# A fused attention and mixture-of-experts layer: the local attention values in 64x64 quarters of the array, in two parts around the second scores

## The edit

Each product of 128 keys by 64 columns becomes two products of 64 keys by 64 columns. The block of 64 keys by 64 queries that the causal mask sets to zero is left out, so half of the products stream 128 queries and half 64. Keys 0 to 63 and keys 64 to 127 are directed at different banks at any one time; in the first part ("crossed") keys 0 to 63 go to `ob[1]` and keys 64 to 127 to `ob[0]`, in the second the other way round. The first part stays between the transposes of window 3 and the second scores and takes windows 0 and 1, then 2 and 3; the second part comes after the second scores, ahead of the global values. The second part waits on a new semaphore `pv_crossed`, counted at the end of the first, and each pair of windows is preceded by a no-operation (`settle`). Windows 2 and 3 of the first part wait together for the copies of turns 1 and 2.

```diff
--- before.py
+++ after.py
@@ -1156,6 +1156,7 @@
             turn_evac = [[sem(f"turn{k}_evac{h}") for h in range(2)] for k in range(len(RUNS))]
             pv_done, o_evac = sem("pv_done"), sem("o_evac")
             out_done, out_read, mask_set = sem("out_done"), sem("out_read"), sem("mask_set")
+            pv_crossed = sem("pv_crossed")
             gd_ready, gathered, gw_ready = sem("gd_ready"), sem("gathered"), sem("gw_ready")
             vg_done, vg_saved, e2_ready, wc = sem("vg_done"), sem("vg_saved"), sem("e2_ready"), sem("wc")
             g_added, silu_ready = sem("g_added"), sem("silu_ready")
@@ -1268,21 +1269,37 @@
                                 if blk == 1:
                                     t.then_inc(s_done[w % 2], 1)
 
-                def values_local(b, g):
+                def values_local(b, g, crossed):
 
                     i, par = b * G + g, g % 2
-                    pe.wait_ge(a_evac, B * G * USES if isinstance(i, int) and i == B * G - 1 else (i + 2) * USES)
-                    if g == 0:
-                        wait(pe, out_read, b * 1)
-                    wait(pe, o_evac, i * 2)
-                    for w in range(W):
-                        wait_turned(pe, (0, 0, 1, 2)[w], i + 1)
-                        for p in range(2):
-                            for c in (2 * p, 2 * p + 1):
-                                r0 = HD * (c % 2)
-                                pe.matmul(ob[p][r0:r0 + HD, w * P:(w + 1) * P],
-                                          vv[par][:, w, HOME[c] * HD:(HOME[c] + 1) * HD],
-                                          pT[:, w, c, :], start=(w == 0), stop=False, skip_group_check=True)
+                    if crossed:
+                        pe.wait_ge(a_evac, B * G * USES if i == B * G - 1 else (i + 2) * USES)
+                        if g == 0:
+                            wait(pe, out_read, b * 1)
+                        wait(pe, o_evac, i * 2)
+                    else:
+
+                        pe.wait_ge(pv_crossed, (i + 1) * 2)
+                    for v in range(W // 2):
+                        if crossed:
+                            for k in ((0,), (1, 2))[v]:
+                                wait_turned(pe, k, i + 1)
+                        settle(pe)
+
+                        for half_rows in range(2):
+                            for k in range(2):
+                                w = 2 * v + (1 - k if half_rows else k)
+                                keys, p = slice(k * HP, (k + 1) * HP), (1 - k if crossed else k)
+                                m0 = HP if half_rows and w % 2 == 0 else 0
+                                m1 = HP if half_rows and w % 2 == 1 else P
+                                for c in (2 * p, 2 * p + 1):
+                                    r0 = HD * (c % 2)
+                                    t = pe.matmul(ob[p][r0:r0 + HD, w * P + m0:w * P + m1],
+                                                  vv[par][keys, w, HOME[c] * HD:(HOME[c] + 1) * HD],
+                                                  pT[keys, w, c, m0:m1], start=(crossed and v == 0 and not half_rows),
+                                                  stop=False, skip_group_check=True)
+                                if crossed and v == W // 2 - 1 and half_rows:
+                                    t.then_inc(pv_crossed, 1)
 
                 def values_global(b, g):
 
@@ -1361,9 +1378,10 @@
                     scores(b, g, 0)
                     if before_it:
                         turn(*before_it, 2)
-                        values_local(*before_it)
+                        values_local(*before_it, True)
                     scores(b, g, 1)
                     if before_it:
+                        values_local(*before_it, False)
                         values_global(*before_it)
                     if after_it:
                         project(*after_it, (0, 1, 2, 3))
@@ -1398,7 +1416,8 @@
                 for g in range(G):
                     step(B - 1, g, last=True)
                 turn(B - 1, G - 1, 2)
-                values_local(B - 1, G - 1)
+                for crossed in (True, False):
+                    values_local(B - 1, G - 1, crossed)
                 values_global(B - 1, G - 1)
                 last_output((G - 1,))
```

## The program it belongs to

```python
qw = q.reshape(B, H, nW, W, HD)                  # W = 128, HD = 64, nW = 4
ll = jnp.einsum('bhnqd,bhnkd->bhnqk', qw, kw) * scale
cm = jnp.tril(jnp.ones((W, W), bool))
ll = jnp.where(cm, ll, NEG).reshape(B, H, S, W)
...
lg = jnp.einsum('bhsd,bhgd->bhsg', q, kg) * scale
lg = jnp.where(gmask, lg, NEG)
attn = jax.nn.softmax(jnp.concatenate([ll, lg], axis=-1), axis=-1)
a_loc = attn[..., :W].reshape(B, H, nW, W, W)
o = jnp.einsum('bhnqk,bhnkd->bhnqd', a_loc, vw).reshape(B, H, S, HD)
o = o + jnp.einsum('bhsg,bhgd->bhsd', attn[..., W:], vg)
o = o.transpose(0, 2, 1, 3).reshape(B, S, H * HD)
return x + jnp.einsum('bse,ed->bsd', o, w_out)
# the layer: x + s * silu(ffn), s this output, ffn a routed and a shared feed-forward
```

## Baseline

| | |
|---|---|
| time, median of 3 runs (lowest, highest) | 748.18 us (746.4, 748.35) |
| profiled execution: own time, span | 748.35 us, 746.6 us |
| TensorE matmul, busy in the span | 708.7 us (95%) |
| TensorE weight load | 599.2 us (80%) |
| VectorE, ScalarE, GpSimd | 498.2, 420.8, 441.8 us |
| mean granted clock of TensorE | 0.987 of full speed |

### One profiled run, no edit

One profiled execution on the slowest core, in us unless ns is written; L12 is line 12 of the kernel. 1 busy time (PEld: TensorE's weight loads), 2 busy tenths in 40 slices (PEclk: granted clock), 3 DMA queues, 4 the chain that ended last, 5 costly groups with the idle time before them and its releaser, 6 DMA issues.

```text
span 746.6 us, 21748 instructions
## 1 busy us (share of the span) xinstructions
PE 708.7 (95%) x7746; PEld 599.2 (80%) x7746; DVE 498.2 (67%) x2087; ACT 420.8 (56%) x1460; POOL 441.8 (59%) x602
## 2 busy tenths in 40 slices
PE   2999999998899999799999999999999999999996
PEld 2888889887899998577887877877877887878865
DVE  5986776754444453387778678588588588587772
ACT  3232332233343433388769578598588588587692
POOL 4585555644513250078758758678587587587571
PEclk9999999999899999999999999999999999999998
DMA  7940000002134320100001001001001001010010
GB/s 189 287 131 22 23 29 29 29 28 65 47 97 137 104 83 20 33 12 20 2 13 41 17 16 38 12 13 39 13 12 38 13 16 34 13 34 16 13 48 15
DMA packets 44612, 34.37 MB, mean 46 GB/s; under 512 B 4704, under 2 KB 39520, under 8 KB 44512
## 3 DMA queue, kind: packets, MB, share of 16 engines
q1 hardware_dynamic: 39552, 23.48, 11.2%
q0 software_dynamic: 4096, 8.40, 4.0%
q10 hardware_dynamic: 864, 1.18, 0.6%
HBM read 20.98 MB, written 12.06 MB: 44 GB/s over the span
## 4 chain that ended last, share of the span: by engine, by line
PE 56%; DVE 2%; ACT 1%; issue 0%; POOL 0%; DVEq 0%
PE bank L1283 8%; PE bank L180 7%; PE bank L1321 7%; PE bank L1334 7%; PE bank L181 6%; PE bank L182 6%; PE bank L1265 5%; PE bank L1293 4%; PE bank L1259 4%; PE bank L1349 1%; DVE late L1457 1%; PE bank L1385 0%; ACT ex L1549 0%; DVE sm L1420 0%; DVE vv L1444 0%
## 5 line engine op out<-in xcount | busy, mean ns | idle before, releaser
L1549 ACT ACTIVATE ex<-sm,nmx 128x160 f32<-128x160 f32 x512 | 211.7, 425 | 7.8 <-DVE nmx L1420 7.8
L1628 POOL TENSOR_TENSOR prob<-ex,rec 128x512 f32<-128x512 f32 x128 | 132.9, 1039 | 99.2 <-DVE rec L1429 99.2
L1420 DVE CUSTOM_DVE_ANT_0 sm<-bank,maskb 128x160 f32<-128x160 f32 x512 | 133.3, 321 | 30.0 <-PE bank L1265 13.9
L1559 ACT ACTIVATE pT<-bank 128x512 f32<-128x512 f32 (+1 forms) x160 | 74.7, 509 | 101.4 <-PE bank L1321 101.4
L1549 ACT ACTIVATION_READ_ACCUMULATOR ex<-sm,nmx 128x1 f32 x512 | 101.3, 198 | 0.0
L632 ACT ACTIVATE sil<-bank 128x512 f32<-128x512 f32 x64 | 38.3, 598 | 110.4 <-PE bank L182 110.2
L348 POOL DMA_INDIRECT xg_dram<-xn_all,dest_all x64 | 65.2, 1018 | 29.9 <-issue 17.1
L1637 POOL DMA_INDIRECT g_st<-eo_dram,gd x64 | 62.6, 978 | 20.9 <-issue 13.3
L672 PEld LDWEIGHTS bank<-wsd,acts 128*128 128x128 f32 x512 | 66.4, 191 | 10.2 <-DVE acts L527 5.3
L527 DVE TENSOR_TENSOR acts<-sil,bank 128x512 f32<-128x512 f32 x64 | 43.5, 686 | 41.2 <-PE bank L182 34.0
L672 PE MATMUL bank<-wsd,acts 128*128 128x128 f32 x512 | 68.0, 276 | 2.9 <-DVE acts L527 2.9
(11 more groups left out here) (227 smaller groups left out, 1741.2 us busy)
## 6 DMA issues: line engine op xcount, KB each, us to landing
xg_dram<-zeros SPq DMA_DIRECT2D x1, 2560.0 KB, 10.8
xgr<-xg_dram SPq DMA_DIRECT2D x8, 320.0 KB, 3.5
eo_dram<-late SPq DMA_DIRECT2D x8, 320.0 KB, 2.8
wge<-in_L_ffn_rg SPq DMA_DIRECT2D x8, 256.0 KB, 3.7
wue<-in_L_ffn_ru SPq DMA_DIRECT2D x8, 256.0 KB, 3.8
wde<-in_L_ffn_rd SPq DMA_DIRECT2D x8, 256.0 KB, 2.9
xn_all<-in_L_attn_x SPq DMA_DIRECT2D x8, 128.0 KB, 3.5
xg_dram<-xn_all,dest_all POOLq DMA_INDIRECT x64
```

Source lines behind the costliest of these rows:

```text
L1420: t = dve.tensor_tensor_reduce(out=sm[w % 2][:, c0 + c, :], in0=o[:, c * KEYS:(c + 1) * KEYS], in1=maskb[:, w, :], scale=-1.0, scalar=BIG, ...
L1549: t = act.activation(ex[w % 2][:, c, :], sm[w % 2][:, c, :], ACT.Exp, bias=nmx[w % 2][:, c:c + 1], scale=-1.0, accum_out=ssum[w % 2][:, c: ...
L1559: act.activation(turned_to(k, h), turned_from(k, h), ACT.Copy).then_inc(turn_evac[k][h], 1)
L1628: t = pool.tensor_tensor(dst[:, w, :, :], ex[w % 2][:, :, k0:k1], rec[w % 2][:].unsqueeze(2).to_broadcast([P, HG, k1 - k0]), ALU.mult)
```

## Timing with the edit

New time over old: 1.0237, so slower.

The kernel takes 765.12 us (median; 764.12 to 767.29), against 747.65 us for the kernel before on the same chip. The ratio is 1.0237, 95% interval 1.0211 to 1.0263: 17.5 us slower.

The account below looks back on a forecast made before the run. TensorE was taken to bound the third stage; streaming saves about 0.3 us a step, but waiting for copies and transitions leave a net +0.6 us, times 32 = +19 us. Predicted 766 us, range 755 to 777.

Parts of the forecast that it names:

- quarters stream in less time: Local values, third stage: 64 smaller instructions take 1.4 to 1.55 us where 1.75 stood, a gain of about 0.3 us a step.
- the second pair of windows waits 0.85 us for the copies: First part: after windows 0 and 1 (0.36 us), windows 2 and 3 idle about 0.85 us for ScalarE's copies of window 3.
- the second scores and the second part end at +0.6 us: Second scores 509.5 to 510.5, second part 0.7 us; global values about 511.4 instead of 510.73: +0.6 us a step, +19 us.
- the terms for transitions: Around the second part: two more transitions of 0.1 to 0.15 us in each step.
- nothing behind absorbs it: Rest of the third stage: nothing behind has idle time to absorb the added 0.6 us a step.
- The other side, 738 us: Copies' wait shorter or given back by earlier second scores; streaming gain alone, about 738 us; chance of faster 0.06.
- the streaming gain: Local values: shorter streaming alone gains about 0.3 us in each of 32 steps.
- TensorE bounds the stage: Third stage, 326 to 737 us: TensorE waited only 2.6 us for other engines, so changes in its order count 32 times.

## Afterwards

### Why the prediction was right

The forecast was 766 us, in the range 755 to 777; the time is 765.12 us, 17.5 us over the kernel before.

**The main cause.** The change takes work out of the one place in TensorE's order where it was covering for two other engines, and puts half of it where nothing is covered. Between the first and the second scores of a step VectorE reads the score banks for 2 us (1.6 us of them are left when the local values start), and ScalarE copies window 3's transposed probabilities for 1.08 us. Before, 1.92 us of local values stood there and TensorE did not wait. After, 0.7 us stand there, TensorE waits some 0.88 us in each of 32 steps (28.5 us in all), and 0.80 us of local values come later. Four runs show it. The old products in the new order, nothing else changed, take 771.88 us, 24 us more than the kernel before. The changed kernel with a quarter of its local values moved back before the second scores takes 756.23 us, 8.9 us less than it. With the wait for the copies taken away (windows 2 and 3 multiplied with other data) it takes 760.76 us, only 4.4 us less, since TensorE then waits 26.2 us for VectorE instead. With VectorE's reads of windows 0 and 1 cut from 160 to 40 columns besides, it takes 749.53 us, 11.2 us less again, while the same cut in the kernel before leaves it at 748.49 us. No run shortens the reads and leaves the wait for the copies in place.

**Step: quarters stream in less time.** Right in size. Forecast 1.4 to 1.55 us a step where 1.75 stood; windows 0 and 1 and windows 2 and 3 of the first part take about 0.35 us each and the second part 0.80 us, 1.50 us in all with one transition. The quarters are not what saves it: with the masked half blocks computed again the same pieces take about 1.91 us, as much as the 1.92 us of the undivided products with their transition, and the kernel takes 773.92 us, 8.8 us more. All of the gain is the blocks left out, which the prediction's figures for one product (0.029 us for 128 queries and four quarters at once, 0.014 to 0.020 for 64) imply but do not say.

**Step: the second pair of windows waits 0.85 us for the copies.** The wait is there, but the agreement with the 0.88 us of the wait rows is partly luck. The forecast reckoned from starts: 1.23 us from the first pair to the second, less 0.36 us of work. By starts the second pair comes after 1.45 us, 0.22 us later than forecast: ScalarE's copies end 1.19 us after the first pair starts, and the second pair follows 0.26 us behind them. The row shows 0.88 us because the modelled end of the first pair lies 0.56 us after its start, not 0.35. The reason given was also half of it. The prediction took this wait as the only one there. VectorE's reads end 0.2 us before the second scores start, and where nothing else holds these they still start 0.1 us behind the reads, so instant copies would have let them start 0.1 us sooner.

**Step: the second scores and the second part end at +0.6 us.** Measured +0.52 us in the step shown, 3.48 us in place of 2.96, and +0.55 us on average. The forecast's own times, 511.4 against 510.73, give 0.67 us, or 21 us in 32 steps; it wrote 0.6 and 19. Two errors met here: the wait was 0.22 us longer, and the terms for transitions were too large by more than that. No transition shows between the first part and the second scores, where 0.13 us was reckoned. The second scores with what follows took 0.88 us, forecast 1.0: the products that come next are quarters like the scores, so the array keeps its tiling. In the kernel of the old products in two parts, where it has to change, the same scores took 522.14 - 521.11 = 1.03 us. The Trainium skill's page "TensorEngine Tiling (Array Packing)", section "Key Properties", says that a change of tiling mode drains TensorE; this case's traces fit that, with 0.15 us more for the scores here, 0.13 us of it between the last of them and the next product.

**Step: nothing behind absorbs it.** Right: the stretch accounts for 17.0 us of the 17.5 measured.

**The other side, 738 us.** The prediction's strongest way to a faster kernel was that the wait for the copies is short or given back, and the streaming gain stands alone. Its first half was mistaken, as the wait was neither short nor given back. Its second half, that a shorter stretch pays in full, fares no better as far as it was tested. With the copies' wait removed and VectorE's reads cut from 160 to 40 columns for windows 0 and 1, the time is 749.53 us, no faster than before, though the stretch from local to global values fell from 2.96 to 2.69 us on average, some 8 us in all. In that run TensorE still waits for VectorE's shortened reads (the second scores start 0.97 us after the local values, with 0.70 us of work between), and what was gained is lost behind the global values. There a loop through ScalarE's exponentials, VectorE's masks and key copies and TensorE's own projections holds the step at 11.31 us, as long as the old one. It was there before, one tenth of a microsecond below the surface. VectorE's copy of the keys, and TensorE's projection that needs it, in the kernel before:

```profile
503.27 0.68 DVE L1440 COPY kT<-bank 128x512 f32<-128x512 f32 x1
```
```profile
504.08 0.39 PE L180 MATMUL bank<-wv,hTs 128*128 128x256 f32 x1
```

The copy ends at 503.95, the projection starts at 504.08, in a step of 11.33 us. That TensorE bounds the stage was thus true by 0.1 us, and a forecast of a gain from TensorE's busy time would probably have failed here even without the two waits. That this loop is what holds that run is read from its trace; no run here shortens the loop itself, and none takes both waits away in full.

The Trainium skill says in the same page, section "PSUM Bottleneck", that after a speedup by tiling the copies out of PSUM may become the limit. The traces here agree in part: ScalarE's 1.08 us of copies and VectorE's 2 us of reads stayed as they were while TensorE's work beside them shrank from 1.92 to 0.7 us. Most of that, 0.80 us, is work moved to another place and not work made faster.

### What to carry to other kernels

A busy engine's work may be cheap or dear by its place: before moving or shortening a piece, ask which other engines' work runs beside it and what comes next in order, and compare when both end (here 1.92 us of local values ended 0.32 us after the reads; 0.7 us would have ended long ahead of them). A wait in the profile names only the releaser that came last; look for the next one behind it before giving its whole length as the gain, since here removing 28.5 us of waits gave 4.4 us. A wait that the modelled end of a matmul covers is in no row of waits; it shows in the distance from the releaser's last record to the start of the waiting one. When two loops are within 1% of each other, price a change on both.

### What the runs showed of the hardware beyond that

- Quarter products of 64 queries in float32 are nearly as quick as their length says, in this stream: 16 instructions, half of 128 and half of 64 queries, took 0.35 us with their weight loads (0.022 each), and lengthening 16 instructions from 64 to 128 queries added 0.21 us (0.013 each). By these two figures an instruction of 128 queries takes about 0.028 us and one of 64 about 0.015 us.
- TensorE starts 0.09 to 0.11 us after the record of VectorE's last read of the banks ends, in all 31 steps of each of three runs (the copies' wait removed, the old products in two parts, both waits shortened).
- A wait of TensorE for its own last product cost more than the streaming of the piece behind it. With a quarter of the local values moved back, pieces of 0.35 us followed one another every 0.77 us (511.17, 511.94, 512.70), so 0.42 us for each such wait, of which the trace shows 0.20 as idle (the modelled end of a piece lies 0.56 us after its start). The Trainium skill's page "TensorEngine Tiling (Array Packing)", section "Gotcha 1: PSUM Pressure", says why one would wait: different row tiles cannot access one PSUM bank at the same time. No run here tries it without.
